# A four-layer graph network kernel: dense chunks out of the sort, records stored by lanes, counting keys loaded early

### What is the reference?

```python
x = x + L0(relu(layernorm(x)))   # messages weight * (h @ W0)[dst] summed over equal src
x = x + L1(relu(layernorm(x)))   # graph attention with 4 heads, softmax over edges of equal dst
x = x + L2(relu(layernorm(x)))   # hypergraph: rows of equal clipped dst averaged, then summed over src
x = x + L3(relu(layernorm(x)))   # messages from edge attributes and h[src], summed over dst
```

### What was edited?

The five dense chunks of round 0 leave the sort and stand directly behind it. The small records are no longer taken out of `rec`: they are put together in lanes in a buffer `rec_l` (98 lanes of 256 records of 4 floats): the weight by GpSimd (when dst is sorted), the key and R_LAST by VectorE. The key is written to both the SRC and the DST field; only DST, R_W and R_LAST of these records are read afterwards. So nothing up to the store depends on `rec` any more, one turn through TensorE goes, and the store moves 98 runs of 4 KB. ScalarE's wait for `rec` moves behind the exchange of the src keys, and VectorE's casts of src and dst behind the sort. The first three groups of counting keys are loaded right behind the small store. (With unsorted dst the weight takes one more turn through TensorE; that path doesn't run here.)

```diff
@@ -54,8 +54,6 @@
 NCHUNK = PER_LANE // CHUNK
 LEFT = N - PER_LANE * P
 DBUF = 5
-SORT_CHUNKS = {8: 1, 9: 1, 10: 1, 11: 1, 13: 1}
-SORT_STEPS = 1
 STEPS = NCHUNK // DBUF
 AHEAD = 3
 SIGN = -2147483648
@@ -248,6 +246,8 @@
         x_in = [big[:, at_:at_ + CHUNK * D].rearrange("p (r c) -> p r c", c=D)
                 for at_ in (0, CHUNK * D, 4608, 4608 + CHUNK * D, XB)]
         assert 2 * CHUNK * D <= 4096 and 4608 + 2 * CHUNK * D <= 8192 and XB + CHUNK * D <= TILES * ROW
+        rec_l = big[0:LANES, XB + CHUNK * D:XB + CHUNK * D + 4 * F].rearrange("p (f c) -> p f c", c=4)
+        assert XB + CHUNK * D + 4 * F <= TILES * ROW
         hw_last = wv_st[:, 95:96]
         worst = wv_st[:, 94:95]
 
@@ -701,6 +701,7 @@
             g_.tensor_copy(r16[:, :, R_SRC], src_i)
             g_.tensor_copy(r16[:, :, R_DST], dst_i)
             g_.tensor_copy(r16[:, :, R_W], wt_in)
+            g_.tensor_copy(rec_l[:, :, R_W], wt_in[0:LANES, :])
             g_.memset(r16[:, :, R_LAST], 0.0)
             g_.tensor_copy(r16[:, :, R_A4:R_A4 + 4], at4_in.rearrange("p (f c) -> p f c", c=4))
             g_.tensor_copy(r16[:, :, R_A8:R_A8 + 8], at8_in.rearrange("p (f c) -> p f c", c=8)).then_inc(rec_ready, 1)
@@ -835,11 +836,12 @@
             before = count[0]
             with pe.If(unsorted > 0):
                 sort_transposes()
-                asked_next()
-                for b in range(2):
-                    last = T.transpose(bank[0][0:LANES, b * P:(b + 1) * P],
-                                       rec[:, :].rearrange("p (t c) -> p t c", c=REC)[:, b::2, R_SRC], ident[:, :])
-                last.then_inc(answered, 1)
+                for c in (R_SRC, R_W):
+                    asked_next()
+                    for b in range(2):
+                        last = T.transpose(bank[0][0:LANES, b * P:(b + 1) * P],
+                                           rec[:, :].rearrange("p (t c) -> p t c", c=REC)[:, b::2, c], ident[:, :])
+                    last.then_inc(answered, 1)
             with pe.If(unsorted < 1):
                 pe.wait_ge(asked, count[0])
                 pe.sem_inc(answered, count[0] - before)
@@ -863,7 +865,6 @@
                 if k == RUNS_AT:
                     to_cols(fa)
                     carries(1, bwd_row)
-                    to_cols(fb)
                     carries(1, fwd_row)
                     to_cols(fa)
             sort_transposes(runs_by_dst)
@@ -1140,11 +1141,11 @@
             unsorted = load_unsorted(act)
             with act.If(unsorted > 0):
                 keep_records("BY_DST", rec, REC)
+                act.wait_ge(R["taken"], NG)
+                act.sem_inc(raw_stored, 16)
             with act.If(unsorted < 1):
                 act.dma_start(rec[:, :].rearrange("p (t c) -> p t c", c=REC),
                               rec_raw.rearrange("(t p) c -> p t c", p=P)).then_inc(raw_stored, 16)
-                act.wait_ge(raw_stored, 32)
-                act.sem_inc(R["taken"], NG)
 
             def exchange_keys(which, n_keys, n_done):
 
@@ -1178,11 +1179,8 @@
             store_flags("dst", 1)
             store_flags("clip", 2)
             act.wait_ge(recs_ready, 1)
-            act.dma_start(rec_d.rearrange("(t p) c -> p t c", p=P),
-                          rec[:, :].rearrange("p (t c) -> p t c", c=REC)[:, :, 0:4]).then_inc(recs_stored, 16)
+            act.dma_start(rec_d.rearrange("(q f) c -> q f c", f=F), rec_l).then_inc(recs_stored, 16)
             act.wait_ge(recs_stored, 16)
-            exchange_keys("src", 3, 2)
-            neighbours("src", 2)
 
             def load_keys(G):
                 if G.from_(UNROLL):
@@ -1190,6 +1188,13 @@
                 part = src_dram[bass.ds(G.g * GE, GE)] if not isinstance(G.g, int) else src_dram[G.g * GE:(G.g + 1) * GE]
                 act.dma_start(key_r[G.place][0:LANES, :], part.partition_broadcast(LANES)).then_inc(keys_at.of(G), 16)
 
+            for g in range(3):
+                load_keys(group(g))
+            exchange_keys("src", 3, 2)
+            neighbours("src", 2)
+
+            act.wait_ge(raw_stored, 32)
+
             def signs(G):
                 if G.from_(1):
                     act.wait_ge(MAPS["signed"], G.g)
@@ -1201,8 +1206,8 @@
                 last.then_inc(MAPS["signed"], 1)
 
             def body(G):
-                load_keys(G)
                 if G.from_(3):
+                    load_keys(G)
                     signs(G.before(3))
             for_groups(act, body)
             for g in (NG - 3, NG - 2, NG - 1):
@@ -1609,6 +1614,8 @@
                 done(V.memset(key_f, float(N)))
                 ask(V.memset(tmp_g[:, 0:1], 0.0))
                 link(V.tensor_copy(key_f[0:LANES, :], bank[0][0:LANES, 0:F]))
+                ask(V.memset(tmp_g[:, 0:1], 0.0))
+                link(V.tensor_copy(rec_l[:, :, R_W], bank[0][0:LANES, 0:F]))
             with dve.If(unsorted < 1):
                 link_, order.off = order.off, start
                 V.tensor_copy(keyl, key_f[0:LANES, :]).then_inc(keys_ready, 1)
@@ -1654,22 +1661,14 @@
                         link(V.tensor_scalar(wts[b][r, 32 + a:P:3], wv_st[r, 32 * k:32 * k + 32], out_scale, None, ALU.mult))
                 link(V.tensor_scalar(fc2[:, :], fc2[:, :], 1.0 / math.sqrt(HID), None, ALU.mult))
 
-            chunks = [(i, q) for i in range(SORT_STEPS) for q in range(DBUF)]
-
             def meanwhile(k):
 
                 if k == WEIGHTS_AT:
                     prepare_weights()
-                if chunks and k == min(SORT_CHUNKS):
-                    dve.wait_ge(dense_ready, 1)
-                    dve.wait_ge(biases_ready, 1)
-                    dve.wait_ge(dvec_in, 80)
-                for _ in range(SORT_CHUNKS.get(k, 0)):
-                    dense_chunk(V, dve, *chunks.pop(0))
                 if k != RUNS_AT:
                     return
-                dve.wait_ge(R["taken"], NG)
                 dve.wait_ge(keys_in, 32)
+                dve.wait_ge(rec_ready, 1)
                 run_flags(keyl, prevl, nextl, "dst")
                 link(V.tensor_scalar(to_int(posf), pos[0:LANES, :], SPARE - 1, None, ALU.bitwise_and))
                 link(V.tensor_scalar(trash, to_int(posf), float(N + 1), None, ALU.add))
@@ -1683,21 +1682,22 @@
                 run_flags(clipl, clprev, clnext, "clip")
                 link(V.tensor_tensor(fa, posf, isl, ALU.mult))
                 spread_last(fa, fb, 1)
-                ask(V.tensor_copy(fa, fb))
-                V.tensor_copy(rec3[:, :, R_LAST].rearrange("p (q b) -> p b q", b=2),
-                              bank[0][:, 0:TILES].rearrange("p (b q) -> p b q", b=2)).then_inc(recs_ready, 1)
+                done(V.tensor_copy(rec_l[:, :, R_SRC], keyl))
+                done(V.tensor_copy(rec_l[:, :, R_DST], keyl))
+                need(order.off)
+                V.tensor_copy(rec_l[:, :, R_LAST], fb).then_inc(recs_ready, 1)
                 dve.wait_ge(recs_ready, 1)
                 link(V.tensor_scalar(fb, keyl, float(M), None, ALU.is_lt))
                 run_sums(fb, fa, 1)
                 to_cols(V.tensor_copy(clnext, fa), cnt_col[:, :])
-                link(V.tensor_copy(idx["src_d"][:, :], rec3[:, :, R_SRC]))
-                link(V.tensor_copy(idx["dst_d"][:, :], rec3[:, :, R_DST]))
 
             sort(key_f, meanwhile)
-            assert not chunks
             dve.wait_ge(keys_stored, 48)
             unpack(idx["e_s"], 3)
 
+            dve.wait_ge(raw_stored, 32)
+            link(V.tensor_copy(idx["src_d"][:, :], rec3[:, :, R_SRC]))
+            link(V.tensor_copy(idx["dst_d"][:, :], rec3[:, :, R_DST]))
             dve.wait_ge(lanes_in, 32)
             done(V.tensor_tensor(jump_e[:, 0:P], dl[:, 0:P], kp[:, 0:P], ALU.subtract))
             done(V.tensor_tensor(jump_o[:, 0:P], dl[:, P:F], dl[:, 0:P], ALU.subtract))
@@ -1736,7 +1736,12 @@
                         if G.from_(1):
                             counts(G.before())
 
-            assert SORT_STEPS == 1 and (STEPS - 2) * UNROLL == NG - 1
+            assert (STEPS - 2) * UNROLL == NG - 1
+            dve.wait_ge(dense_ready, 1)
+            dve.wait_ge(biases_ready, 1)
+            dve.wait_ge(dvec_in, 80)
+            for q in range(DBUF):
+                dense_chunk(V, dve, 0, q)
             dense_and_ranks(1)
             first, each = order.off, UNROLL * 6
             with dve.Fori(2, STEPS - 1) as i:
```

### What did one profiled run look like?

The page is one execution under the profiler, slowest core; times in us unless marked ns, Lnnn a source line. Parts: engine busy times, 40 slices in busy tenths (PEclk is TensorE's granted clock), DMA queues, the critical chain, the costliest instruction groups (busy, mean ns, idle before and its releaser), DMA issues.

```text
span 3396.4 us, 37399 instructions
## 1 busy us (share of the span) xinstructions
PE 1667.8 (49%) x7334; PEld 1259.3 (37%) x7334; DVE 1835.4 (54%) x5774; ACT 980.2 (29%) x2755; POOL 2380.7 (70%) x2037
## 2 busy tenths in 40 slices
PE   0147638880000455545155333677766745555553
PEld 0046626770000122222044233445544535544553
DVE  4778868880000455555555677433333348666664
ACT  0012226660000354445133455322222222122120
POOL 0057777778888777777043777688888878888887
PEclk9975558985555578888655555766667668777766
DMA  1999963334444223333287455565656656555554
GB/s 60 129 247 400 398 237 77 78 69 37 36 37 36 64 79 78 81 79 78 63 259 233 110 129 128 114 111 116 113 111 118 113 113 134 114 116 111 114 115 74
DMA packets 331762, 417.03 MB, mean 123 GB/s; under 512 B 84380, under 2 KB 244979, under 8 KB 331381
## 3 DMA queue, kind: packets, MB, share of 16 engines
q0 software_dynamic: 128576, 118.54, 24.5%
q1 hardware_dynamic: 151290, 248.59, 22.1%
q10 hardware_dynamic: 51838, 49.33, 7.0%
HBM read 242.05 MB, written 174.22 MB: 123 GB/s over the span
## 4 chain that ended last, share of the span: by engine, by line
POOL 29%; issue 10%; PE 3%; DVE 3%; DMA 3%; ACT 1%; ACTq 1%; SPq 0%; DVEq 0%; POOLq 0%
POOL out_dram L685 18%; POOL work L671 11%; PE bank L893 1%; DMA work<-gat_coefficients 1%; ACT work L1226 1%; PE bank L973 1%; DVE work L1949 0%; POOL work L752 0%; DMA work<-flags_dst 0%; DVE work L1820 0%; PE bank L1036 0%; DVE work L1986 0%; DVE work L1987 0%; DVE work L1985 0%; DVE work L1930 0%
## 5 line engine op out<-in xcount | busy, mean ns | idle before, releaser
L1820 DVE TENSOR_TENSOR_SCAN work<-work,bank 128x512 f32<-128x512 bf16 (+1 forms) x294 | 363.9, 1263 | 315.5 <-PE bank L893 298.4
L937 PE MATMUL bank<-ident,work 128*128 128x128 f32 x392 | 96.4, 427 | 588.5 <-ACT work L1226 588.5
L685 POOL DMA_INDIRECT out_dram<-work,idx_add_s x196 | 313.6, 1600 | 63.1 <-issue 58.5
L723 POOL DMA_INDIRECT rec_s<-rec_d,idx_e_s x196 | 229.7, 1172 | 182.1 <-DMA rec_d<-rec 122.7
L685 POOL DMA_INDIRECT out_dram<-big,idx_add_d x196 | 313.7, 1601 | 59.7 <-issue 58.8
L685 POOL DMA_INDIRECT out_dram<-big,idx_add_s x196 | 306.3, 1563 | 62.2 <-issue 54.5
L1226 ACT ACTIVATE work<-work 128x128 f32<-128x128 f32 x784 | 317.3, 481 | 105.2 <-DVE work L1815 105.2
L1219 ACT ACTIVATE work<-work,eps_col 128x4 f32<-128x4 f32 (+1 forms) x196 | 58.5, 298 | 988.2 <-DVE work L1796 985.4
L1888 DVE TENSOR_TENSOR work<-big,w_K 128x512 f32<-128x512 f32 x49 | 33.9, 692 | 542.5 <-DMA work<-out_dram,idx_dst_d 542.5
L937 PEld LDWEIGHTS bank<-ident,work 128*128 128x128 f32 x392 | 76.9, 223 | 635.2 <-issue 424.3
L893 PE MATMUL bank<-ident,work 128*128 128x128 f32 x392 | 104.3, 418 | 301.4 <-ACT work L1226 170.2
(11 more groups left out here) (321 smaller groups left out, 4824.5 us busy)
## 6 DMA issues: line engine op xcount, KB each, us to landing
out_dram<-big SPq DMA_DIRECT2D x71, 726.0 KB, 11.7
big<-in_x_dram SPq DMA_DIRECT2D x71, 704.0 KB
edge_w<-work SPq DMA_DIRECT2D x49, 512.0 KB, 2.8
work<-edge_w ACTq DMA_DIRECT2D x49, 512.0 KB, 3.7
work<-flags_src SPq DMA_DIRECT2D x98, 128.0 KB
gat_h<-work SPq DMA_DIRECT2D x49, 256.0 KB
work<-flags_dst SPq DMA_DIRECT2D x98, 128.0 KB
work<-gat_h SPq DMA_DIRECT2D x49, 256.0 KB, 3.9
```

The source lines that it names most:

```text
L685: g_.indirect_dma_start(table[:, :], bass.IndirectOffsetOnAxis(ap=of[:, at_:at_ + 1], axis=0), row, None, compute_op=ALU.add).then_inc(add ...
L723: g_.indirect_dma_start(rec_s[:, 4 * at_:4 * at_ + 4], None, rec_d, bass.IndirectOffsetOnAxis(ap=idx["e_s"][:, at_:at_ + 1], axis=0)).then ...
L937: last = T.transpose(bank[2 * G.slot + t // 4][:, t % 4 * P:(t % 4 + 1) * P], h8[G.slot][:, t * P:(t + 1) * P], ident[:, :])
L1820: return V.tensor_tensor_scan(to, flag_b[G.place][rows, :], of, before if G.from_(1) else 0.0, ALU.mult, ALU.add)
```

### How fast was the old version?

| | |
|---|---|
| median of 3 runs | 3407.14 us (3396.76 to 3410.12) |
| profiled execution | 3398.49 us, span 3396.4 us |
| busy share | TensorE 49%, VectorE 54%, ScalarE 29%, GpSimd 70% |
| stage 1 | 0 to 491.87 us, where stage 2's first gather starts |
| DMA | 417.03 MB in the whole, mean 123 GB/s |

### What was expected?

The DMA-limited dense stream was taken to end last, starting stage 2 19.5 us sooner: 3379 us from the profiled execution, 3387.6 from the median of 3407.14. Forecast 3385 us, range 3368 to 3400.

### Did it help?

Run time went down by 0.83%.

The changed kernel takes 3377.82 us (median of 6 runs, 3374.93 to 3381.73); the kernel before 3405.29 (6 runs, 3396.76 to 3410.12). The ratio is 0.9917 [0.9904, 0.993]: faster by 27.5 us. The profiled execution took 3377.46 (span 3375.2) against 3398.49: 21.0 less.

The account below looks back on a forecast made before the run.

Parts of the forecast that it names:

- What bounds the stage: Before stage 2: the dense stream, limited by DMA, ends last at 472.4 us, with the gathers ready 16 us earlier.
- rival 4: End of stage 1: VectorE paces the dense stream, so the gathers end last; gain 35 us, 3371 us; chance 0.08.
- the transfers swallow it: Dense stream: moved pairs cost more than 4.10 us beside the gathers; gain 3 to 5 us, 3402 us; chance 0.07.
- The keys: In the sort: keys stay behind the records' load, so the runs start at 110.5 us after VectorE idles 6 us.
- rival 2: In the sort: keys pass the records' load, runs start at 104.7 us; gain 25 us, 3380 us; chance 0.22.
- through by about 92: In the sort: four x loads (2.9 MB) finish by about 92 us; the records' load then ends at 106 us.
- VectorE is at the runs at 104.7: In the sort: without the 17.76 us stall and four chunks (7.0 us), VectorE reaches the runs at 104.7 us.
- From the runs on: Runs to sorted edges: 52.05 us instead of 55.0, edges sorted at 162.6 us, 21.9 us sooner.
- The six loads and stores more: Dense stream to chunk 65: six loads and six stores more than before, 63.9 pairs at 4.10 us, 262 us.
- The dense stream: After the sort: chunk 65 at 430.5 us against 449.01, 18.5 us sooner, with an unchanged tail to stage 2.
- The gathers: GpSimd's gathers beside the dense stream: start at 162.9 us, take 289.2 us, and would allow stage 2 at 456.7.
- Rival 6: Gathers beside the dense stream slow down from 1.475 us each and decide from 324 us; 3425 us; chance 0.04.

Follow-up runs that it names:

- row_more: The changed kernel with one more row of x (64 KB, read by nobody) loaded with each dense chunk; 3397.77 us, one run.
- thin_add: The changed kernel with the bias added to only one of the 11 rows of each dense chunk after round 0; 3366.32 us, one run.
- store_only: The changed kernel with the five dense chunks put back into the sort; 3395.36 us, ratio 0.9962 to the kernel before.
- gathers_late: The changed kernel with the gathers held back until VectorE has compared its first group of counting keys; 3392.22 us, one run.
- late_chunks: The changed kernel with three dense chunks in the sort, behind the flags of round 12 and after rounds 13 and 14; 3379.92 us, ratio 0.9901.
- spread_three: The changed kernel with 97-lane edge loads cut into 96 and 1, and three dense chunks late in the sort; 3368.28 us, ratio 0.9885.
- after: The changed kernel itself, with the whole change against the kernel before; 3377.82 us, ratio 0.9917.
- keys_first: The changed kernel with the records' load issued behind the small store and the first counting keys; 3378.19 us, one run.
- keys_late: The changed kernel with the first three loads of counting keys behind the src keys and neighbours again; 3383.98 us, ratio 0.993.
- chunks_only: The kernel before with only the five dense chunks moved behind the sort; 3394.09 us, ratio 0.9962.
- spread: The changed kernel with each edge load of 97 lanes cut into 96 and 1; 3370.72 us, ratio 0.9876 to the kernel before.

### Why was the prediction right, step by step?

**What bounds the stage: right.** The dense stream ends last, SyncE releases stage 2, the gathers are done before, and DMA limits the stream: row_more and thin_add show it from both sides. Rivals 4 (the gathers end last) and 5 (the transfers swallow it) fall for the kernel after, though rival 4's end is seen in store_only, gathers_late, late_chunks and spread_three; not its reason (room in the DMA engines), but gathers that start later or run longer.

**The keys: right in order and time, wrong in what VectorE does meanwhile.** They stayed behind the load and let VectorE go at 110.35 (forecast 110.5); rival 2 falls. The working holds as well. From 84 to 92 us in after the queue of x moved 2.80 MB and ScalarE's queue 0.07; from 92 to 106.5 us ScalarE's queue moved 1.54 MB, nearly alone, at 110 GB/s, which is the "through by about 92" and the 106 of the prediction. (The share of that queue alone is 126% there, and 137% in the window 100 to 105 of the earlier trace rows: a share over 1 does not need two queues.) What the prediction did not have is that the keys stand in ScalarE's issue and not only in the queue. The wait was 2.01 us and not 6: the step "VectorE is at the runs at 104.7" was 3.6 us short. The removed stall had covered GpSimd's copies; without it they collide with the sort (0.29 to 3.29 us for one instruction, and a little more beside it). The wait for the keys took this up, which was luck: had the keys come as early as in rival 2, the 3.6 us would have been missing from the gain. keys_first, where they do, shows it.

**From the runs on: right.** 52.1 us to the sorted edges (forecast 52.05), first gather 163.4 (162.9), chunk 0 at 165.99 (166.0), the small store 3.0 us (under 6.8). The six loads and stores more were right too: from 166 to 429.3 us SyncE's queue moved 93.51 MB, 63.9 pairs.

**The dense stream: right to 1.2 us.** Chunk 65 at 429.32 (430.5), and the tail to stage 2 took 41.1 us against 41.9. So 21.4 us instead of 19.5.

**The gathers: right for this kernel, but 289.2 us is no constant.** To the end of the last issue they took 290.9 us in after. From first to last start, however, they took 287 to 301 us over these kernels (without thin_add), and between after (290) and keys_late (301) the gathers and VectorE's additions have the same code. With 12 us of slack even 301 would have fitted here; it decided store_only. Rival 6 was right in that work beside the gathers lengthens them, at 12 us of the 35 that it needed (324 - 289). thin_add shows that VectorE's additions do it; what makes their effect differ from kernel to kernel is open.

**The total.** From the median shown (3407.14) less 19.5 the sum gave 3387.6; the measured 3377.82 is 9.8 lower. 1.9 of this is the kernel before (3405.29 beside it), 1.9 stage 1. The remaining 6 us are not in stage 1, and in the profiled executions not behind it either (span less start of stage 2: 2904.5 before, 2904.8 after). That rest varies from 2903.5 us (chunks_only) to 2913.0 (spread) in kernels that are equal there, and a gap of 6 between medians and one pair of profiles lies within it; no run explains it further. So the account of stage 1 (21.4 us) is shown, and that the medians moved by 27.5 is not fully explained.

### What carries over to other kernels?

Where two streams end side by side, price a change for both and add up only at their common end. store_only brought the dense stream forward by 17 us and stage 2 by 4, and three chunks in the sort only moved the end to the other stream. Give the length of a stream as a range, too: the gathers varied by 14 us between kernels that do the same work. When a stall is taken out, look at what other engines do in that window, since the stall may have hidden a collision. And look at a load whose DMA share stays at 0.06: cutting 97 lanes into 96 and 1 won 12 us more of stage 1, over half of the 21 that the whole change gave there.

### What did the runs show of the hardware?

- An engine can stand in the issue of a DMA: 21.6 us behind the load of 25,088 records on its queue, 0.56 us without it; and up to 18.3 us among loads of 97 lanes, 0.3 us when these were cut into 96 and 1.
- 392 KB in 16-byte pieces took 49.5 to 54.5 us to store, 98 runs of 4 KB at most 3.0 us.
- VectorE and GpSimd hold each other up both ways: copies of GpSimd made a 0.29 us instruction last 3.29, and VectorE's additions made 196 indirect issues last 1181 ns in the mean instead of the 984 of the kernel that adds one row.
